# Queries and keys projected in transposed form, rope halves exchanged by DMA, values projected for head pairs, stages unrolled

**Profile.** One profiled execution on the slowest core, in us unless ns is written; L12 is line 12 of the kernel. 1 busy time (PEld: TensorE's weight loads), 2 busy tenths in 40 slices (PEclk: granted clock), 3 DMA queues, 4 the chain that ended last, 5 costly groups with the idle time before them and its releaser, 6 DMA issues.

```text
span 514.5 us, 10399 instructions
## 1 busy us (share of the span) xinstructions
PE 469.9 (91%) x2864; PEld 401.0 (78%) x2864; DVE 414.3 (81%) x1023; ACT 328.7 (64%) x845; POOL 303.2 (59%) x416
## 2 busy tenths in 40 slices
PE   3857899999999999999999999999999998988995
PEld 2646688888888879788878787888888876777784
DVE  3888788788888787878787878797878798999875
ACT  1755566676867676767676767667776756537442
POOL 4359658585757676657667676768585844140300
PEclk9968799999999999999999999999999999999999
DMA  8300000000000000000000000000000000000001
GB/s 289 135 0 3 0 2 1 2 1 0 0 0 0 0 0 0 0 1 2 1 1 2 2 1 1 0 0 0 0 0 0 0 1 1 1 1 0 22 22 41
DMA packets 5918, 6.85 MB, mean 13 GB/s; under 512 B 448, under 2 KB 4928, under 8 KB 5888
## 3 DMA queue, kind: packets, MB, share of 16 engines
q1 hardware_dynamic: 5200, 4.07, 2.4%
q0 software_dynamic: 544, 2.04, 1.0%
q10 hardware_dynamic: 144, 0.39, 0.3%
HBM read 5.44 MB, written 1.05 MB: 13 GB/s over the span
## 4 chain that ended last, share of the span: by engine, by line
PE 76%; DVE 13%; issue 4%; ACT 3%; POOL 2%; DMA 2%; DVEq 0%; POOLq 0%; ACTq 0%
PE ps L892 56%; PE ps L906 17%; DVE probsT_lo L733 3%; DMA probs<-in_w_o 2%; PE ps L970 2%; DVE normed L690 1%; DVE rotated L740 1%; DVE neg_max L697 1%; DVE v_lo L717 1%; ACT v_hi L566 1%; PE ps L943 1%; DVE probs L818 1%; DVE probs L825 1%; DVE cos_part L715 1%; DVE probsT_lo L830 1%
## 5 line engine op out<-in xcount | busy, mean ns | idle before, releaser
L470 POOL TENSOR_SCALAR probs<-probs,inv_sum 128x128 f32<-128x128 f32 (+7 forms) x128 | 97.3, 760 | 81.4 <-DVE inv_sum L702 81.4
L457 POOL TENSOR_TENSOR sin_part<-qk_raw,sin_sb 128x256 f32<-128x256 f32 x128 | 94.5, 738 | 49.1 <-ACT v_hi L566 48.4
L733 DVE TENSOR_TENSOR probsT_lo<-ps,probsT_hi 128x512 fp32r<-128x512 f32 (+2 forms) x192 | 103.7, 548 | 11.5 <-ACT probsT_hi L575 11.3
L575 ACT CAST probsT_hi<-ps 128x512 fp32r<-128x512 f32 (+2 forms) x192 | 91.6, 486 | 31.9 <-PE ps L906 30.5
L553 ACT ACTIVATE probs<-ps,neg_max 128x128 f32<-128x128 f32 (+7 forms) x128 | 96.3, 753 | 20.8 <-DVE neg_max L697 20.8
L906 PE MATMUL ps<-ident,probs 128*128 128x128 f32 x592 | 99.5, 278 | 10.0 <-DVE v_lo L717 8.2
L697 DVE TENSOR_REDUCE neg_max<-ps 128x1 f32<-128x128 f32 (+7 forms) x128 | 96.0, 750 | 11.2 <-PE ps L970 11.2
L463 POOL TENSOR_TENSOR rotated<-cos_part,sin_part 128x256 f32<-128x256 f32 x120 | 89.5, 746 | 13.0 <-DVE v_lo L717 4.7
L565 ACT COPY qk_raw<-ps 128x256 f32<-128x256 f32 x128 | 47.8, 374 | 67.3 <-PE ps L892 64.9
L715 DVE TENSOR_TENSOR cos_part<-ps,cos_sb 128x256 f32<-128x256 f32 x128 | 54.0, 422 | 43.4 <-ACT v_hi L566 42.4
L906 PEld LDWEIGHTS ps<-ident,probs 128*128 128x128 f32 x592 | 68.5, 142 | 19.9 <-DVE v_lo L717 12.1
(11 more groups left out here) (124 smaller groups left out, 879.9 us busy)
## 6 DMA issues: line engine op xcount, KB each, us to landing
rows<-in_x SPq DMA_DIRECT2D x2, 512.0 KB, 9.8
out_dram<-rows SPq DMA_DIRECT2D x4, 256.0 KB, 2.3
probs<-in_w_qk SPq DMA_DIRECT2D x1, 896.0 KB, 12.9
attnT<-in_w_gate_up POOLq DMA_DIRECT2D x1, 640.0 KB, 10.0
probs<-in_w_vT POOLq DMA_DIRECT2D x1, 512.0 KB, 6.5
probs<-in_w_o POOLq DMA_DIRECT2D x1, 512.0 KB, 9.1
sin_sb<-in_sin_t SPq DMA_DIRECT2D x1, 512.0 KB, 10.5
hT<-in_w_mod ACTq DMA_DIRECT2D x1, 384.0 KB, 4.5
```

The costliest lines, as they stand in the source:

```text
L457: pool.tensor_tensor(view(sin_part[:, t % 2, :], [[D, 2], [HALF, 2], [1, HALF]]), swapped, view(sin_sb[:, t, :], [[0, 2], [HALF, 2], [1, H ...
L470: pool.tensor_scalar(probs[:, t % 4, 0:w], probs[:, t % 4, 0:w], inv_sum[:, t:t + 1], 1.0, ALU.mult, ALU.mult).then_inc(probs_ready, 1)
L575: act.copy(probsT[t // TPB][0][:, j0:j0 + k, P * (t % TPB):P * (t % TPB + 1)], bank[:, 0:k * P].rearrange("p (j i) -> p j i", i=P)).then_i ...
L733: dve.tensor_tensor(lo, bank[:, 0:k * P].rearrange("p (j i) -> p j i", i=P), hi.bitcast(F32), ALU.subtract).then_inc(ring_done, 1)
```

**Old kernel.**

- time, median of 3: 515.79 us (515.78 to 515.96)
- span of the profiled execution: 514.5 us
- TensorE matmul busy: 469.9 us, 91%
- VectorE busy: 414.3 us, 81%
- ScalarE busy: 328.7 us, 64%
- GpSimd busy: 303.2 us, 59%
- mean granted TensorE clock: 0.979
- chain that ended last: TensorE 76%, VectorE 13%, issue 4%, ScalarE 3%, GpSimd 2%, DMA 2%

**Computes.**

```
h = layernorm(x) * (1 + ca) + sa
q = _rope(einsum('btm,mhd->bthd', h, w_aq));  k = _rope(einsum('btm,mhd->bthd', h, w_ak))
v = einsum('btm,mhd->bthd', h, w_av)
# _rope: even, odd = halves of d;  concat([even*cos - odd*sin, even*sin + odd*cos])
s = einsum('bihd,bjhd->bhij', q, k) / 128 - 1e30 * (i < j)
o = einsum('bhij,bjhd->bihd', softmax(s), v)
r = einsum('bihd,hdm->bim', o, w_ao)
x = x + ga * r
```

**Change tried.** q and k are projected with the head dimension on the partitions (weights as the stationary side, 512 rows of h as the moving side), in four chunks a head: Q n c, with c % 2 for q or k and c // 2 for the half of the rows. VectorE multiplies the chunk by the sine and cosine tables; two DMAs exchange the halves of the partitions of the sine product; GpSimd adds (step a), ScalarE casts hi (step h), GpSimd makes lo (step l). Two buffers (SLOTS) carry the chunks. No R step is left. Values are projected by V steps, two tiles of 256 columns (two heads) each. The output of A is copied by ScalarE and added by GpSimd rather than added by VectorE. The scale 1/128 goes into the q weights. The expert weights are loaded over the rope tables once the last projection is done, by the step K 2, now in the last stage; the zeroing of the sums is gone. All stages are unrolled. In the feed-forward part only names of steps and some buffers change.

```diff
-T' 5 0; N' 7; A' 0 0 1; A' 0 1 2; I' 7; T' 6 0; S 0; T' 5 1
+T' 5 0; N' 7; A' 0 0 1; A' 0 1 2; I' 7; T' 6 0; S 0; T' 5 1; a 3
-X 0; I 0; S 1; T' 6 1; N 0; A' 0 2 3
+X 0; I 0; S 1; T' 6 1; N 0; A' 0 2 3; h 3
-O' 0; T' 7 0; A' 0 3 4; X 1; N 1; T' 7 1; I 1; S 2
+O' 0; T' 7 0; A' 0 3 4; X 1; N 1; T' 7 1; I 1; S 2; l 3
-R 1 0; S 3; R 1 1; A' 1 0 2; P+ 0; I 2; A' 1 2 3; N 2; X 2; P+ 1; A' 1 3 4; T 0 0; N 3; X 3; S 4; I 3
+S 3; A' 1 0 2; Q+ 0; I 2; A' 1 2 3; N 2; X 2; A' 1 3 4; T 0 0; N 3; X 3; S 4; I 3
-T 1 0; X 4; P+ 2; S 5; T 2 0
+T 1 0; X 4; Q+ 1; S 5; T 2 0; a+ 0
-P+ 3; A' 1 4 5; N 4; S 6; I 4; P+ 4; X 5
+A' 1 4 5; N 4; S 6; I 4; h+ 0; X 5; l+ 0; a+ 1
-A' 1 5 6; N 5; A' 1 6 7; P+ 5; T 3 0; I 5; A' 1 7 8
+A' 1 5 6; N 5; A' 1 6 7; Q+ 2; T 3 0; I 5; A' 1 7 8; h+ 1; l+ 1
-S 7; X 6; P+ 6; N 6; T 4 0; R+ 0 0; I 6; T 4 1; O' 1; X 7; R+ 0 1; P+ 7
+S 7; X 6; N 6; T 4 0; I 6; T 4 1; v 0; O' 1; X 7; Q+ 3; a+ 2; h+ 2; l+ 2; v 1
...
+    B * H - 1: {2: "L 2 0; L 2 1", 0: "K 2; K 3"},
...
+            pair, unit = ((n + 1) // 2, rest[0]) if n % 2 else (n // 2, 2 + rest[0])
...
-            walk(None, START, -1)
-            for b in range(B):
-                n = b * H
-                walk(None, stage_text(n), n)
-                with eng.Fori(0, LOOPED) as p:
-                    walk(p, stage_text(n + 1), n + 1)
-                    walk(p, stage_text(n + 2), n + 2)
-                walk(None, stage_text(n + H - 1), n + H - 1)
-            walk(None, LAST, B * H)
-            walk(None, expert_text(), None)
+            for text, n in texts():
+                walk(text, n)
...
+                wait_ring(sp, ring_done, unit)
+                for to, of in ((0, HALF), (HALF, 0)):
+                    sp.dma_start(swapped[to:to + HALF, slot, :],
+                                 sin_part[of:of + HALF, slot, :]).then_inc(halves_swapped[slot], 16)
...
+                wait_ring(sp, ring_done, max((("Q", last, CHUNKS - 1), ("V", last // 2, 3)), key=RI.get))
+                sp.dma_start(st_gu, w_gate_up).then_inc(ffn_loaded, 16)
+                sp.dma_start(st_dn, w_down).then_inc(ffn_loaded, 16)
...
+            def add_rope(n, c):
+                _, slot, used = rope_chunk(n, c)
+                pool.wait_ge(halves_swapped[slot], 32 * used)
+                pool.tensor_tensor(turned[:, slot, :], turned[:, slot, :], swapped[:, slot, :],
                                    ALU.add).then_inc(rotated_ready, 1)
+            def qk_lo(n, c):
+                g, slot, _ = rope_chunk(n, c)
+                pool.wait_ge(qk_hi_ready, g + 1)
+                pool.tensor_tensor(qk_part(n, c, 1), turned[:, slot, :], qk_part(n, c, 0).bitcast(F32),
+                                   ALU.subtract).then_inc(qk_ready, 1)
...
+            def rope_products(unit):
+                _, n, c = unit
+                g, slot, _ = rope_chunk(n, c)
...
+                if g >= SLOTS:
+                    dve.wait_ge(qk_ready, g - SLOTS + 1)
+                cols = cols_of(c // 2)
+                wait_ring(dve, ring_filled, unit)
+                dve.tensor_tensor(sin_part[:, slot, :], bank_of(unit), sin_sb[:, cols], ALU.mult)
+                dve.tensor_tensor(turned[:, slot, :], bank_of(unit), cos_sb[:, cols], ALU.mult).then_inc(ring_done, 1)
...
-                    ins = product(bank[:, 0:QKV], hT_hl, wqkv, lambda a: a[:, P * t:P * (t + 1)], lambda a: a[:, head, :])
-                elif kind == "R":
-                    n, k, s = of
-                    wait_tile(pe, rotated_ready, p, n, TPB * k + TPB - 1)
-                    ins = turn(bank, [rotated[:, t, D * s:D * (s + 1)] for t in range(TPB * k, TPB * (k + 1))])
+                    half = slice(D * (c % 2), D * (c % 2) + D)
+                    ins = product(bank, wqk, hT_hl, lambda a: a[:, n % H, half], lambda a: a[:, cols_of(c // 2)])
+                elif kind == "V":
...
+                    for t in (2 * u, 2 * u + 1):
+                        ins = product(bank[:, 2 * M * (t % 2):2 * M * (t % 2 + 1)], hT_hl, wvo,
+                                      lambda a: a[:, P * t:P * (t + 1)], lambda a: a[:, h:h + 2, :])
```

More of the change, by code:

```diff
@@ L30 @@
 NBLK = 2
+CHUNKS = 4
+SLOTS = 2
 PAIRS = 5
@@ L139, in steps, with texts @@
     for step in text.replace("\n", ";").split(";"):
[L140 to L148, removed]
+        if not step.strip():
+            continue
+        name, *rest = step.split()
+        rest = tuple(map(int, rest))
+        if name == "v":
+            pair, unit = ((n + 1) // 2, rest[0]) if n % 2 else (n // 2, 2 + rest[0])
+            if pair < B * H // 2:
+                yield ("V", pair, unit)
+        elif name[0] not in HEAD_STEPS:
+            yield (name[0],) + rest
+        else:
+            head = n + {"'": -1, "+": 1}.get(name[1:], 0)
+            if 0 <= head < B * H:
+                yield (name[0], head) + rest
+def texts():
+    return ([(START, -1)] + [(stage_text(n), n) for n in range(B * H)] + [(LAST, B * H), (expert_text(), None)])
 def ring_plan(kinds):
-    texts = [(START, -1)] + [(stage_text(n), n) for n in range(B * H)] + [(LAST, B * H), (expert_text(), None)]
-    every = [s for text, n in texts for s in steps(text, n)]
+    every = [s for text, n in texts() for s in steps(text, n)]
     return {s: i for i, s in enumerate(s for s in every if s[0] in kinds)}
@@ L184, in build @@
         OUT_BANK, RING0 = 4, 5
[L187 to L189 removed]
+        wqk = [sb(f"wqk_{s}", [P, H, 2 * D], F32R) for s in ("hi", "lo")]
+        wvo = [sb(f"wvo_{s}", [P, H, M], F32R) for s in ("hi", "lo")]
         router_sb = sb("router_sb", [P, E])
[L191 to L192 removed]
+        tables = sb("tables", [P, 2, T])
+        cos_sb, sin_sb = tables[:, 0, :], tables[:, 1, :]
         ident = sb("ident", [P, P])
@@ L218, in build @@
         k_hl = [[sb(f"k_{s}{k}", [P, T], F32R) for s in ("hi", "lo")] for k in range(2)]
[L219 to L223, removed]
+        v_head = [[sb(f"v_head_{s}{k}", [P, TPB, 2 * M], F32R) for s in ("hi", "lo")] for k in range(2)]
+        v_tail = [sb(f"v_tail_{s}", [P, TPB, 2 * M], F32R) for s in ("hi", "lo")]
+        turned = sb("turned", [P, SLOTS, BLOCK])
+        sin_part = sb("sin_part", [P, SLOTS, BLOCK])
+        swapped = sb("swapped", [P, SLOTS, BLOCK])
         probs = sb("probs", [P, 4, T])
@@ L268, in coef_buf @@
         def coef_buf(i):
-            return rotated[:, 2 * (i % 4):2 * (i % 4) + 2, :].rearrange("p a (t d) -> p (a t) d", d=P)
+            part = (turned, sin_part)[i % 4 // 2]
+            return part[:, i % 2, :].rearrange("p (t d) -> p t d", d=P)
         def yT(j):
@@ L275, in build @@
         norm_hl = [hT_hl, hT_hl, hT_hl, q_hl[0]]
-        x_loaded = sem("x_loaded")
+        x_loaded = [sem(f"x_loaded{k}") for k in range(NBLK)]
         x_last_loaded = sem("x_last_loaded")
@@ L309, in build @@
         ring_done = sem("ring_done")
-        sin_ready = sem("sin_ready")
+        halves_swapped = [sem(f"halves_swapped{k}") for k in range(SLOTS)]
         rotated_ready = sem("rotated_ready")
+        qk_hi_ready = sem("qk_hi_ready")
+        qk_ready = sem("qk_ready")
         scores_filled = sem("scores_filled")
@@ L332, in build, with wait_tile, wait_ring @@
         stored = sem("stored")
[L334 to L342, removed]
+        def wait_tile(eng, s, n, t):
+            eng.wait_ge(s, TILES * n + t + 1)
+        def wait_ring(eng, s, unit, back=0):
             order = SPLIT if s is ring_hi_ready else RI
-            eng.wait_ge(s, pos(p, order[unit] + 1 - back, PER))
+            eng.wait_ge(s, order[unit] + 1 - back)
         def bank_of(unit):
@@ L395, in _ @@
         def _(sp):
-            sp.dma_start(rows[:, 0], x[0].rearrange("(t p) m -> p t m", p=P)).then_inc(x_loaded, 16)
             sp.dma_start(c_sb[:], cT).then_inc(c_loaded, 16)
+            for k in range(NBLK):
+                sp.dma_start(rows[:, 0, tiles_of(k), :],
+                             x[0].rearrange("(k t p) m -> k p t m", p=P, t=TPB)[k]).then_inc(x_loaded[k], 16)
             sp.dma_start(ident[:], ident_in).then_inc(ident_loaded, 16)
             sp.dma_start(st_qk[:, 0:1, :], w_qk[:, 0:1, :]).then_inc(qk_loaded, 16)
-            sp.dma_start(cos_sb[:], cos_t).then_inc(tables_loaded, 16)
-            sp.dma_start(sin_sb[:], sin_t).then_inc(tables_loaded, 16)
+            sp.dma_start(cos_sb, cos_t).then_inc(tables_loaded, 16)
+            sp.dma_start(sin_sb, sin_t).then_inc(tables_loaded, 16)
             sp.dma_start(causal_f, causal).then_inc(tables_loaded, 16)
@@ L404, in _, with swap_halves, load_experts, store @@
             sp.dma_start(rows[:, 1], x[1].rearrange("(t p) m -> p t m", p=P)).then_inc(x_last_loaded, 16)
-            for j in range(B * NBLK):
+            def swap_halves(unit):
+                _, n, c = unit
+                _, slot, _ = rope_chunk(n, c)
+                wait_ring(sp, ring_done, unit)
+                for to, of in ((0, HALF), (HALF, 0)):
+                    sp.dma_start(swapped[to:to + HALF, slot, :],
```

(110 more changed lines are left out.)

357 lines of the change are left out of this document (157 added, 200 removed).

**Forecast.** The prediction took TensorE to bound the head stages: 515.8 - 40.4 (transposes) + 6 (expert weights) + 1 (start) + 2 (GpSimd's order) = 484.4 us. It forecast 484 us, 80% between 470 and 500.

**Effect.** New time over old: 1.138, so slower.

The changed kernel takes 586.75 us (median of 4 runs, 585.5 to 587.72) against 515.78 us before (4 runs, 515.68 to 515.96): 1.138 times the time, 95% interval 1.136 to 1.140. It is 71 us slower.

A forecast was written before the change was run, and what follows sets the result against it.

The forecast's parts named there:

- TensorE stays the limit, so nearly all of what it saves counts: Sixteen head stages: TensorE, busy 27.32 and 26.52 of 28 us, should stay the limit; nearly all of 40 us counts.
- The transposes are worth 40.4 us: Head stages: removing 256 of 320 transposes of rotated queries and keys saves TensorE 40.4 us, 2.5 us a stage.
- GpSimd's wide operations take about 1.35 us, its work 13.5 us a stage: Head stages: ten 512-column operations, about 1.35 us each, replace sixteen of 0.74 us; 13.5 us, with normalising 20 of 24.
- The expert weights at the head of the last stage cost 6 us: Head of the last stage: ScalarE waits for weights loaded after the last projection; 640 KB took 10.0 us; 6 us lost.
- GpSimd's order costs a few tenths a stage, 2 us in all: Head stages: GpSimd's fixed order, standing behind each exchange, may cost a few tenths a stage, 2 us in all.
- 1 us more at the start, where the exchange is exposed: At the start of the kernel: the exchange by DMA is exposed and costs 1 us more.
- Unrolling counts as nothing: All stages: unrolling removes a few loop turns, counted as nothing.
- The strongest way to end slower: each exchange by DMA exposed by 0.8 us: 64 chunks: slow exchanges hold normalising on GpSimd, two slots stop the next projection; 527 us; slower overall had 0.07.

**Why the prediction was wrong.**

The prediction was 484 us, 80% between 470 and 500, with 0.92 for faster. The kernel took 586.75 us, 71 us more than before and not 32 less.

**The main cause.** The change turned a stage that TensorE paced into one serial chain through four engines. The rope of queries and keys became a relay: addition on GpSimd, cast on ScalarE, lo part on GpSimd; the output of a head became a copy on ScalarE and an addition on GpSimd. All engines walk one fixed text of steps, and each of these steps stands in line ahead of the normalising, casts and exponents that TensorE waits for. The middle stage went from 25.0 to 28.2 us, some 44 us in all, while no engine was busy for more than 24.6 of the 28.2 us. It is shown by what the edits gave: with the output added on VectorE again the kernel took 561.4 us; with lo parts and output on VectorE and the one-off work spread over the stages 546.3 us; and with that kernel's work left on its engines, but four steps of the relay of two chunks later in the text, 532.5 us, with stages of 25.0 us where TensorE had its full clock. The clock is no rival for the middle stages of the changed kernel: they took 28.2 us at a granted clock of 1.00 and of 0.94. The second cause is the placing of the work that is done once, which made two stages 37 us long (the first batch's gating and second layernorm in one, the expert weights in the other): with this work spread over the stages and all else as changed the kernel took 572.9 us, 13.9 us less.

**Step by step.**

- *TensorE stays the limit, so nearly all of what it saves counts.* This is the step that failed. It compared sums of busy time (GpSimd 20 of a 24 us stage, and so under the limit) and took no account of order. A sum under the stage's length says that an engine could keep up, not that its work is done when the next engine comes to need it. With the lo parts moved to VectorE, GpSimd had 74.5 us less work, the kernel gained only 7 us, and GpSimd waited 77 us more.
- *The transposes are worth 40.4 us.* Mis-sized as well. The mean of one is 282 ns, but the chain has four of them in 0.44 us, 0.11 us each, so 256 are 28 us of TensorE's time, 1.8 us a stage. The stages agree: TensorE's busy time in one at the full clock fell from 24.3 us to 22.5 in the kernel that took 532.5 us. Busy time of a group holds the tail of each matmul, which overlaps the next one. The Trainium skill, "TensorE: Matmul & The Clock Gate", gives the latency of one matmul and the gap of back-to-back ones as two figures (sections "Single matmul latency" and "Back-to-back issue gap"); the trace agrees that they differ, 282 ns against 110.
- *GpSimd's wide operations take about 1.35 us, its work 13.5 us a stage.* Right in size: they take 1.28 us, and GpSimd was busy for 18.4 us of a stage, under the 20 that were counted. It was never the question.
- *The expert weights at the head of the last stage cost 6 us.* Right in kind and a little small: TensorE waits 8.6 us there, and the stage in which this falls grew by 8.3 us more than its neighbours. The 640 KB landed in 3.8 us, not 10.0; the rest is ScalarE's and VectorE's splitting, which stands in the way too.
- *GpSimd's order costs a few tenths a stage, 2 us in all.* The mechanism was named, fixed order, and taken for small. With ScalarE's and VectorE's order in it, the toll was 3.2 us a stage, and it swallowed the transposes' 1.8 us besides.
- *1 us more at the start, where the exchange is exposed.* Too small: the first exponent came 19 us later and stage 0 was 12.6 us shorter, 6.5 us net. Without the exchange this part was 2.2 us shorter. The second batch's statistics and normalising now stand together at the head of stage 0, where TensorE waits 14.5 us, but spread over the stage again they gave only 1.6 us. The rest stays open.
- *Unrolling counts as nothing.* No run changed it alone. The time in which the chain waits for nothing that the profile shows was 4% of the span before and 3% after.
- *Left out: the gating and second layernorm of the first batch, moved into stage 9.* The whole diff shows the move. Stage 9 took 37.3 us where its neighbours take 28.2, and 28.2 with the steps back in the last stage, which with the expert weights' splitting in its middle took 4.4 us more.
- *The strongest way to end slower: each exchange by DMA exposed by 0.8 us.* The wrong rival, though its second half (a normalising held behind the rope, and two buffers that stop the next product) was near. With the exchange left out the kernel took 584.1 us, and its middle stages still 28.2.

**What stays open.** The unchanged 25.0 us of the best stage, in the kernel of 532.5 us, say that the removed transposes gave nothing even then: TensorE is busy for 1.8 us less and waits 2.5 us instead of 0.7. Its longest gap, 2.0 us, stands behind a part of the relay that was not moved: a row maximum, a normalising, the addition, cast and lo part of a key chunk, another row maximum and a lo part of the probabilities take 7.1 us one behind the other. Whether another order would bring the stage under 25 us was not tried. More than two buffers for the chunks were not tried either, so the 35.2 us that VectorE waited for GpSimd's lo part of q before a chunk's first product are not split from the rest. How much the relay's place is worth with everything else of the change left alone is not known: the kernel that tried it had the last lo part behind a normalising, just ahead of the scores that need it, and took 617.9 us. What brings the stretches at half clock, 13 of the 17.5 us by which the kernel of 532.5 us is slower than the one before, is open too.

**What to carry to other kernels.**

Before moving work from one engine to others in a kernel where all walk one order, write down the chain that one item goes through, with each hand-over, and ask for each step what stands behind it in that engine's line; sums of busy time don't answer this. Put the taker of a hand-over so late in the order that the giver is long done, and no later than its own reader allows. One-off work gathered in one place of a stage stopped every engine there; spread over the steps of a stage most of it was hidden. And take TensorE's saving from the spacing of its instructions in the chain, not from the busy time of their group.

**What the runs showed of the hardware.**

Stretches of TensorE at half clock came in some stages and not in others with the same steps. In the kernel with the relay moved to the wrong place, the output on VectorE and the one-off work spread, a stage took 30.7 us with them (granted clock 0.89) and 27.5 us without, and in the kernel of 532.5 us 26.6 (0.94) and 25.0 us. TensorE's longest gap is 2.0 us in all four, so the gap alone does not tell. In the changed kernel, where TensorE waits 5.0 us a stage, a stretch cost nothing: 28.2 us either way.

A tiny operation of VectorE took as long as GpSimd's large one beside it. The timeline of the changed kernel (start, us):

```profile
38.56 3.96 POOL L426 TENSOR_TENSOR wqk_lo<-probs,wqk_hi 128x1792 fp32r<-128x1792 f32 x1 [2.27 <-ACT wqk_hi L502]
38.71 3.83 DVE L675 TENSOR_SCALAR mean<-mean_sum 128x8 f32<-128x8 f32 x1
42.46 0.15 DVE L676 SCALAR_TENSOR_TENSOR gap<-mean_gap 128x8 f32<-128x8 f32 x1
```

Eight columns took 3.83 us, where its neighbours of the same size took 0.15 to 0.17 us, and it ended with GpSimd's subtraction. The same operation took 3.83 to 3.84 us beside the same subtraction in three other kernels (output on VectorE, its addition alone there, no exchange), and 0.17 us at its three other places in this one. No run isolated it.

In the kernel with only the output's addition on VectorE, 12 of GpSimd's 64 additions of the rope, those beside VectorE's, took 1.72 to 1.75 us instead of 1.28, and VectorE's 0.96 instead of 0.69:

```profile
201.23 0.96 DVE L728 TENSOR_TENSOR attnT<-attnT,headT 128x512 f32<-128x512 f32 x1
...
201.61 1.73 POOL L438 TENSOR_TENSOR turned<-turned,swapped 128x512 f32<-128x512 f32 x1
```

The Trainium skill, "GPSIMD Engine Reference", section "Specifications", says that GpSimd shares its SBUF interfaces with VectorE, with contention for VectorE's instructions that run in a 2-port mode or have two SBUF inputs. These additions have two SBUF inputs and agree; the eight-column operation has one, and no trace shows its mode.

The exchange of partition halves by DMA was cheaper than feared: 128 DMAs of 128 KB, 2.3 us from issue to landing, for at most 2.7 us of the kernel's time.
